# Block-sparse attention loop: masks in 32x32 blocks, a fourth bank in the ring of exponentials, a sum weighed in one piece, a third weight buffer

**Profiler page.** How to read it: one execution, slowest core, us unless ns; L and a number is a source line. 1 busy time by engine, 2 the same in 40 slices (tenths; PEclk the granted TensorE clock), 3 DMA queues, 4 the chain that set the end, 5 groups by cost and what they waited for, 6 DMA issues and landing times. The chain is left out here.

```text
span 3917.3 us, 87847 instructions
## 1 busy us (share of the span) xinstructions
PE 3234.5 (83%) x36196; PEld 1484.2 (38%) x36256; DVE 2819.6 (72%) x4293; ACT 2311.6 (59%) x3868; POOL 1236.0 (32%) x1018
## 2 busy tenths in 40 slices
PE   6999999899867767699988888887995676776799
PEld 1222222266511121156533333333453554554445
DVE  8898899587679999887746667755535667656643
ACT  3888888766554555266532566665645564543565
POOL 1100100055537778545533000001004665452100
PEclk7999999899968788799999999998997676756799
DMA  4101010100010010100045011101000000000100
GB/s 102 28 9 28 20 21 5 37 2 2 11 32 17 17 33 17 35 15 2 13 71 76 10 38 32 27 21 53 1 9 3 4 4 4 4 4 3 31 7 17
DMA packets 136019, 84.34 MB, mean 22 GB/s; under 512 B 92386, under 2 KB 107539, under 8 KB 135491
## 3 DMA queue, kind: packets, MB, share of 16 engines
q1 hardware_dynamic: 132870, 74.45, 8.8%
q0 software_dynamic: 2688, 4.20, 0.7%
q10 hardware_dynamic: 64, 0.07, 0.0%
HBM read 46.97 MB, written 18.33 MB: 17 GB/s over the span
## 5 line engine op out<-in xcount | busy, mean ns | idle before, releaser
L993 DVE TENSOR_REDUCE attn_peak_halves<-attn_ps 128x2 f32<-128x1024 f32 x512 | 601.4, 1218 | 54.8 <-PE attn_ps L824 47.1
L946 ACT ACTIVATE attn_weights<-attn_ps 128x512 f32<-128x512 f32 x1024 | 531.1, 601 | 97.3 <-PE attn_ps L852 97.2
L2991 DVE TENSOR_REDUCE sparse_peak<-sparse_ps 128x4 f32<-128x1024 f32 x256 | 309.6, 1223 | 136.2 <-PE sparse_ps L2617 134.5
L1254 POOL TENSOR_TENSOR moe_hidden<-moe_exact,moe_hidden 128x512 f16<-128x512 f32 x256 | 296.7, 1163 | 331.9 <-ACT moe_hidden L1238 323.4
L3693 POOL TENSOR_TENSOR delta_q<-delta_q,delta_weighted 128x512 f32<-128x512 f32 x240 | 322.2, 1369 | 238.8 <-ACT delta_weighted L4087 238.7
L2844 ACT ACTIVATE sparse_weights<-sparse_ps 128x512 f32<-128x512 f32 (+1 forms) x512 | 272.0, 585 | 173.6 <-PE sparse_ps L2684 87.9
L250 PE MATMUL moe_ps<-moe_xT_halves,moe_w_halves 128*128 128x512 f16 x1536 | 364.0, 384 | 9.3 <-DVE moe_w_halves L1271 5.9
L1789 POOL TENSOR_TENSOR mamba_out_c<-mamba_states,mamba_c_rep 128x1024 f32<-128x1024 f32 x128 | 301.4, 2366 | 167.9 <-DVE mamba_states L1856 136.7
L852 PE MATMUL attn_ps<-attn_q_stack,attn_k_stack 50*128 50x512 f16 x1024 | 321.2, 385 | 27.0 <-ACT attn_weights L946 7.1
L250 PE MATMUL ffn_ps<-ffn_layers,ffn_h_halves 128*128 128x512 f16 x1536 | 334.5, 379 | 3.5 <-ACT ffn_gate L3236 3.5
L1575 PE MATMUL mamba_ps<-mamba_stack,mamba_spread 96*128 96x512 bf16 x512 | 194.0, 482 | 138.8 <-DVE mamba_states L1856 78.3
(11 more groups left out here) (450 smaller groups left out, 6280.9 us busy)
## 6 DMA issues: line engine op xcount, KB each, us to landing
mamba_stack<-mamba_parts SPq DMA_DIRECT2D x96, 128.0 KB, 2.4
sparse_factor<-sp_factor SPq DMA_DIRECT2D x24, 256.0 KB
sp_halves<-sparse_parts SPq DMA_DIRECT2D x8, 512.0 KB, 3.1
ffn_h<-in_h SPq DMA_DIRECT2D x4, 1024.0 KB, 7.8
attn_q_stack<-attn_halves SPq DMA_DIRECT2D x96, 32.0 KB
attn_k_stack<-attn_halves SPq DMA_DIRECT2D x96, 32.0 KB
attn_halves<-attn_hp SPq DMA_DIRECT2D x8, 384.0 KB, 3.1
attn_q_stack<-attn_peak_rows SPq DMA_DIRECT2D x128, 2.0 KB
```

The lines of the kernel that those rows point to most:

```text
L946: act.activation(weights[:, at % 2, h, :], use.slot, ACT.Exp).then_inc(*key_act.one())
L993: dve.tensor_reduce(peak_halves[:, turn % PEAKS, keys, at:at + 2], use.slot, AX_X, ALU.max).then_inc(*score_dve.one())
L1254: pool.tensor_tensor(low, exact_sb[:, i % 3, :], hidden[:, i // EB % 3, i % EB, 0, :], ALU.subtract).then_inc(*hidden_low.one())
L2991: dve.tensor_reduce(peak[:, at % PEAKS, unit // 2, 4 * r:4 * r + 4], use.slot.rearrange("p h (a k) -> p (h a) k", a=2), AX_X, ALU.max).the ...
```

**Old kernel.**

- time, median of 3 runs: 3937.93 us (3936.81 to 3938.05)
- span of the profiled execution: 3917.3 us
- instructions: 87847
- busy: PE, PEld: 3234.5 us (83%), 1484.2 us (38%)
- busy: DVE, ACT, POOL: 2819.6 us (72%), 2311.6 us (59%), 1236.0 us (32%)
- exponentials of the loop (L2844 ACT, x512), begin: 2162.4 to 2656.0 us

**Computes.**

```python
NUM_HEADS, BLOCK, TOPK, WINDOW = 16, 32, 8, 128
block_scores = jax.nn.softmax(imp, axis=-1).sum(axis=2)
_, idx = jax.lax.top_k(block_scores, TOPK)
sel_k = jnp.take_along_axis(kb, gidx, axis=2).reshape(B, nh, TOPK * BLOCK, hd)
sel_v = jnp.take_along_axis(vb, gidx, axis=2).reshape(B, nh, TOPK * BLOCK, hd)
selected_out = _attn(q, sel_k, sel_v)
wmask = (j <= i) & (j > i - WINDOW)
sliding_out = _attn(q, k, v, mask=wmask[None, None])
out = g[..., 0:1] * compressed_out + g[..., 1:2] * selected_out + g[..., 2:3] * sliding_out
out = out.transpose(0, 2, 1, 3).reshape(B, L, H)
return out @ Wo + bo
```

**Patch.**

- `lay_mask` replaces each mask product by four products of a 32x32 diagonal block of the identity, each with its own row strip and column strip. The masks get a second copy, turned by 32 rows, so that the second head of a pair reads other row strips than the first; the copies for key products are turned by two and three strips.
- In the window's steps the scores' masks are laid ahead of both key masks instead of between them.
- Bank 7 joins the ring of key banks when the loop starts; `weigh` takes a bank from that ring and ScalarE's copy frees it. Both steps of a sum are weighed in one go, once in two steps, with the copy right behind it in the schedule.
- The exponentials turn through three weight buffers; the third is the memory of `k_value` and `v_value`, which the loop does not need.
- The `warm` products inside the loop are gone (10 in one step of every round of the first two quads); those after it write a score bank.

```diff
@@ -111,6 +111,10 @@
     def __init__(self, slots):
         self.slots, self.n, self.over = slots, 0, Counter()
         self.before = [None] * len(slots)
+
+    def add(self, slot):
+        self.slots.append(slot)
+        self.before.append(None)
 
     def take(self, by):
         at = self.n % len(self.slots)
@@ -1928,8 +1932,8 @@
         row_step = load("row_step", [P, 2])
         w_out = load("w_out", [P, D])
         select = load("select", [P, 2, 32], F32, dram["head_select"])
-        mask_q = load("mask_q", [P, 4, P], BF16)
-        mask_k = load("mask_k", [P, 4, P], BF16)
+        mask_q = load("mask_q", [P, 2, 4, P], BF16)
+        mask_k = load("mask_k", [P, 2, 4, P], BF16)
         bias_row = sbuf("bias_row", [P, D])
         given.append((bias_row, dram["s_b_out"].broadcast_to([P, D])))
         ident_bf = sbuf("ident_bf", [P, P], BF16)
@@ -1944,8 +1948,8 @@
         sums = sbuf("sums", [P, 2, GROUPS, T])
         weights = sbuf("weights", [P, 2, GROUP, BANK])
         q_value = sbuf("q_value", [P, 2, T])
-        k_value = sbuf("k_value", [P, T])
-        v_value = sbuf("v_value", [P, T])
+        kv_value = sbuf("kv_value", [P, 2, T])
+        k_value, v_value = kv_value[:, 0], kv_value[:, 1]
         parts = sbuf("parts", [P, 2, 2, T], F16)
         means = sbuf("means", [P, 2, BLOCKS])
         mean_rows = sbuf("mean_rows", [P, 2, HEADS * BLOCKS])
@@ -1980,16 +1984,16 @@
         block_inverse_rows = factor[:, 0:HALVES, :]
         numerators = q_value[:].rearrange("p h (a q) -> p h a q", a=2)
         ps = stack.enter_context(nc.psum_tensor("sparse_ps", [P, 8, BANK], F32))
-        out_acc = ps[:, 7, :]
+        weight_slots = [weights[:, 0], weights[:, 1], kv_value[:].rearrange("p n (h q) -> p (n h) q", q=BANK)]
         norm = Norm(net, sbuf, (), xn, xT, known=known)
 
...
...
@@ -2215,11 +2220,12 @@
                             yield "exp", g, half, s, h
                         yield "pair", g, half, s, pair
                         yield from next_score()
-                        if g % GROUPS < 2 and n == 5 and pair == 0:
-                            yield ("warm", 10, *pending)
-                        if pending:
-                            yield ("sum" if pair else "weigh", *pending)
-                    pending = (g, half, s)
+                        if pair == 0 and pending:
+                            yield ("weigh", *pending)
+                            yield ("sum", *pending)
+                            pending = None
+                    if s % 2:
+                        pending = (g, half, s // 2)
                     yield from between(g, n)
             last = B - 1
             yield "invert", last, 0
@@ -2230,12 +2236,12 @@
             yield "spread", last, 0
             yield "numerators", last, 1
             yield "below", last, 1
-            yield "warm", 16, *pending
+            yield "warm", 16, last
             yield "under", last, 1
             yield "scale", last, 0
             yield "blend", last, 0
             yield "project", last, 0
-            yield "warm", 20
+            yield "warm", 20, last
             yield "invert", last, 1
             yield "keep", last, 1
             yield "spread", last, 1
@@ -2252,9 +2258,11 @@
                  "block_power": (key_ring, "act", 1), "block_out": (key_ring, "act", 1), "block_invert": (key_ring, "dve", 1),
                  "block_score": (key_ring, "dve", 1), "lay_scores": (key_ring, "dve", 1),
                  "locate": (key_ring, "dve", 1), "split": (key_ring, "act", 1), "score": (score_ring, "dve", 1),
-                 "turn_peaks": (key_ring, "act", 1), "exp": (key_ring, "act", 1),
+                 "turn_peaks": (key_ring, "act", 1), "exp": (key_ring, "act", 1), "weigh": (key_ring, "act", 1),
                  "numerators": (key_ring, "act", 2), "project": (score_ring, "dve", 1)}
         for piece in schedule():
+            if piece[0] == "widen":
+                key_ring.add(ps[:, 7, :])
             if piece[0] in takes:
                 ring, by, count = takes[piece[0]]
                 uses[piece] = [ring.take(by) for _ in range(count)]
...
@@ -2572,12 +2580,14 @@
                     pe.matmul(use.slot[:, 0:1], top_apart[:].rearrange("g h c j -> g (h c j)"), ones[:],
                               start=True, stop=True).then_inc(*key_full.one())
 
-                def warm(n, *step):
-                    if step:
-                        g, half, s = step
-                        pe.wait_ge(*summed.at(sum_no(g, half, s // 2) - (1 - s % 2)))
+                def warm(n, *batch):
+                    spare = ps[:, 7, :]
+                    if batch:
+                        use = one("project", *batch, 0)
+                        wait_empty(pe, use, score_empty)
+                        spare = use.slot[:, 1, :]
                     for _ in range(n):
-                        pe.matmul(out_acc, ident_bf[:], mask_q[:].rearrange("p a k -> p (a k)"), start=True, stop=True)
+                        pe.matmul(spare, ident_bf[:], mask_q[:, 0].rearrange("p a k -> p (a k)"), start=True, stop=True)
 
                 def lay_scores(b):
                     use = one("lay_scores", b)
@@ -2593,13 +2603,18 @@
                         made = pe.transpose(use.slot[:, tile(j)], chosen_v[:, tile(j)], net.ident[:])
                     made.then_inc(*key_full.one())
 
+                def lay_mask(out, mask, copy, turned, begin, count):
+                    for h in range(GROUP):
+                        at, rows = (h + turned) % GROUP, of_head((h + turned) % GROUP, 32)
+                        pe.matmul(out[of_head(h, 32), :], ident_bf[rows, 32 * at:32 * at + 32],
+                                  mask[rows, copy, begin:begin + count, :].rearrange("p a k -> p (a k)"),
+                                  start=True, stop=False, skip_group_check=True)
+
                 def mask_scores(g, half, unit):
                     use, t = one("score", g, half, unit), TPC * half + unit // 2
                     wait_empty(pe, use, score_empty)
-                    mask = (mask_q[:, 2:4] if t else mask_q[:, 0:2]).rearrange("p a k -> p (a k)")
                     for p in range(2):
-                        pe.matmul(use.slot[:, p, SELECTED:], ident_bf[:], mask, start=True, stop=False,
-                                  skip_group_check=True)
+                        lay_mask(use.slot[:, p, SELECTED:], mask_q, p, p, 2 if t else 0, 2)
 
                 def selected_scores(g, half, unit):
                     quad, slot = g % GROUPS, g // GROUPS % SLOTS
@@ -2668,16 +2683,12 @@
                             near_scores(*unit)
                         return
 
-                    def mask_keys(use):
-                        begin = 0 if first else 1
-                        wait_empty(pe, use, key_empty)
-                        pe.matmul(use.slot[:, begin * P:], ident_bf[:], mask_k[:, begin:, :].rearrange(
-                            "p a q -> p (a q)"), start=True, stop=False, skip_group_check=True)
-
-                    mask_keys(heads[0][0])
+                    begin = 0 if first else 1
                     if unit:
                         mask_scores(*unit)
-                    mask_keys(heads[1][0])
+                    for i, (use, rows) in enumerate(heads):
+                        wait_empty(pe, use, key_empty)
+                        lay_mask(use.slot[:, begin * P:], mask_k, i, 2 + i, begin, 4 - begin)
 
                     def products(keys, queries, count):
                         col = P * (keys + queries - 2 * first + 1)
@@ -2695,34 +2706,34 @@
                     if unit:
                         near_scores(*unit)
 
-                def weigh(g, half, s):
-                    b, head, kind = g // GROUPS, GROUP * (g % GROUPS), s // 2
-                    w = weights[:, step_no(g, half, s) % 2]
-                    pe.wait_ge(*key_act.at(one("exp", g, half, s, GROUP - 1).over))
-                    if s % 2 == 0:
-                        pe.wait_ge(*key_act.at(one("lay" if kind else "split", b, *([1] * kind)).over))
-                        if g or half or kind:
-                            pe.wait_ge(*summed.at(sum_no(g, half, kind) - 1))
-                    if kind == 0:
-                        for h in range(GROUP):
-                            made = pe.matmul(out_acc[32 * h:32 * h + HD + 1, :], p_values[:, b, s, GROUPS * h + g % GROUPS, :],
-                                             w[:, h, :], start=s == 0, stop=s == 1)
-                    else:
-                        first = TPC * half + 2 * (s - 2)
-                        at = first % TPC
-                        for keys, queries, count in ((first, first, 2), (first - 1, first, 1), (first + 1, first + 1, 1)):
-                            if keys < 0:
-                                continue
-                            col, to = P * (keys + queries - 2 * first + 1), P * (at + queries - first)
+                def weigh(g, half, kind):
```

(73 more changed lines are left out.)

**Effect.** Change in run time: -1.7%.

| | before | after |
|---|---|---|
| time, median of 4 runs each | 3937.37 us | 3871.55 us (3863.82 to 3874.34) |
| ratio | | 0.9834, 95% interval 0.9819 to 0.9848 |
| span of the profiled execution | 3917.3 us | 3862.0 us |
| instructions | 87847 | 92355 |
| busy: PE, DVE, ACT | 3234.5, 2819.6, 2311.6 us | 3192.9, 2807.8, 2308.1 us |

The account below looks back on a forecast made before the run. TensorE, closest to its limit, loses time to short waits both ways; with cheaper masks and warm-ups gone, VectorE becomes longest. The loop falls from 495 to some 430 to 440 us, 60 us less: 3878 us, range 3840 to 3918.

Parts of the forecast that it names:

- The time: Whole kernel: 3878 us, range 3840 to 3918; loop some 430 to 440 us instead of 495; faster 0.86, within 0.2% 0.05.
- The way to it: Loop: TensorE needs about 64 to 70 us per 100 of before; VectorE, now longest, ends up about 80 to 85% busy.
- masks side by side: Loop masks: 32x32 blocks sharing neither row nor column strip run together, taking 55 to 85 us off 171 us.
- the warm-ups go: Loop: nearly all of the 10-product warm-ups, 18.7 us of TensorE, are saved.
- lets ScalarE run ahead: Loop: the fourth bank and third weight buffer let ScalarE run ahead; no separate size given.
- Why a bank does it: Loop: key products and their masks wait for exponentials to empty one of only three banks; no size given.
- The clock: Middle of the loop: granted clock of 0.97 read from the profile before; no change of it forecast.
- Weighing in one go: Loop, against the gain: two steps weighed together hold TensorE about 2 us; ScalarE has two 0.6 us exponentials in hand.
- The third weight buffer: Loop: with the fourth bank it lets ScalarE run ahead; no size of its own.
- The other side: Loop: added mask products and weight loads do not overlap, lengthening TensorE 100 us or more; about 4000 us; slower 0.09.

**Why the prediction was right, and why its main cause was the wrong one.**

**The time: right.** 3878 us was forecast with a range of 3840 to 3918; the kernel takes 3871.55, 66 us less where 60 were forecast. The loop was to shrink from 495 to some 430 to 440 us; it went from 493.6 to 429.4.

**The way to it: a premise that missed, and luck in the closeness.** TensorE was to need no more time than VectorE, and VectorE, 80 to 85% busy, was to set the length of the loop. By the prediction's own 70.20 us in 100 those shares give 409 to 434 us, not 430 to 440. And neither came about: TensorE stayed the busiest engine, 355 of the 430 us (83%), and VectorE was busy for 314 (73%). That the sum came within 7 us of the time is in part luck.

**What carries it: wrong in its weight.** The prediction led with TensorE: masks side by side save 55 to 85 us, the warm-ups go, TensorE stops being the longest, and the fourth bank "lets ScalarE run ahead" besides. The main cause is the fourth bank in the ring that the exponentials turn through. (Ratios are to the kernel before as it ran beside each of the others: 3929.84 us for the first two named here.) With that bank taken out of the ring of exponentials and all else as changed, the kernel took 3936.97 us, 1.0025 of the time before: no gain at all. With the 32x32 blocks taken out instead (one full product for each mask), it took 3876.29 us, 0.9861. Built up in one order, by ratios to the kernel before: weighing in one go, three buffers, the masks' new order and no warm-ups in the loop, with full masks and three banks, 0.9957 (17 us less); the fourth bank on top 0.9861 (38 us more); the blocks on top 0.9834 (11 us more, with intervals of 0.9842 to 0.9881 and 0.9819 to 0.9848 that overlap, so the size of that last step is rough). The length of the loop tells the same: 493.6, 487.0, 440.9, 429.4 us, 46 of 64 us by the bank. Each price hangs on what is already there: with the blocks in, the fourth bank is worth 1.0025 - 0.9834, or 75 us (61 in the loop, 490.9 for 429.4); the blocks alone on the kernel before gain 20 us.

**Why a bank does it: right as a wait, too small in the sum.** The prediction said that key products and masks wait for exponentials to empty one of three banks. It did not price it. TensorE takes its pieces in a fixed order, two banks at a time: with three, the second product of a pair cannot start until the first exponential of the pair before has ended, and everything behind it in TensorE's order, scores for VectorE among it, stands too. The weight loads ahead of key masks and key products waited 52.8 + 47.5 = 100 us for exponentials before; with four banks 6.4 + 2.6 + 1.9 = 11 us are left. With the fourth bank kept apart they waited 110 us again. VectorE's wait for scores fell with it, from 132.5 to 85.3 us, and was 129.8 with the bank apart.

**The masks: side by side, as forecast, and most of it off the path.** The forecast was 55 to 85 us less of TensorE's time on masks. A set of masks for two heads' keys and scores takes 0.37 us to the next product by 16 blocks and 0.75 by four full products. One block lasts as long as one full product (286 and 278 ns for 256 columns); the saving is that blocks run together. Busy time of the masks fell from 171 to 130 us in the rows. But 48 of the 256 full products for key masks have no record in the trace before, where their weight loads are all there; at 390 ns each that makes about 190 us before, an estimate, and 60 us saved, as forecast. What was wrong is that this saving was to become a shorter loop. With the fourth bank present, masks by full products instead of blocks take 55 us more over all their runs in the trace and lengthen the loop by 11.5 us only: TensorE's wait for VectorE ahead of the score masks is 28.2 us with them and 49.6 with blocks. The other 22 us are not itemised; the lower clock takes a part that no run separates. The Trainium skill, "TensorE: Matmul & The Clock Gate", section "Measured speedup vs the span model", says that 16 tiles of 32x32 run at once, each adding about 4 ns; the trace agrees, with eight blocks of 256 columns in 0.30 us. The Trainium skill, "TensorEngine Tiling (Array Packing)", section "Restrictions and Gotchas", says that different row tiles cannot access one PSUM bank at the same time. Here four row strips write four partition strips of the same bank. Two full products of 512 columns take 0.59 us where one takes 0.38, or 0.21 us for each further one; by an estimate from that, blocks of 512 columns on four row strips that took turns in a bank would add three times that, 0.63 us, to the first; eight of them, in two banks, took 0.41 us together. The measurement decides, for blocks that write different partitions.

**The clock: missed.** The prediction took 0.97 as given and had no term for a change of it. Blocks lower it. Ahead of the loop the granted clock was 0.72 and 0.79 in two stretches of 32 and 38 us with blocks and 0.89 and 0.87 with full masks there alone, with TensorE busy for nearly the same time, 26.2 and 32.6 us against 25.9 and 32.2; TensorE spent more of those stretches at 1.2 GHz instead of 2.4. In the last 34 us before the first exponential it stood at 1.2 GHz for 27 us with blocks, and for 7 of the last 26 us with full masks; products that are the same in both lasted longer with blocks, 416 for 299 ns and 544 for 419. The stretch from the layer's first normalised tile to its first exponential lasted 224.4 to 224.5 us in all four kernels with blocks in it, and 216.1 to 216.3 in all four with full masks: 8 us given back before the loop begins. In the loop the mean clock was 0.92 with blocks and 0.97 without; with the fourth bank apart 0.89 and 0.95, and there the kernel with blocks was the slower one by 27 us. Of these the profiled executions hold 8 ahead of the loop and 4 in it; that the clock is the reason of all 27 is argued, not shown. With blocks and the loop's warm-up products the mean was 0.96, and no run puts the warm-ups back into the changed kernel, so what their removal costs beside blocks stays open. With full masks restored ahead of the loop alone the 8 us came back in that stretch, but the median, 3870.09 us, did not move measurably.

**Weighing in one go: the wait forecast is there, a loss is not.** The prediction set against its gain that two steps weighed together hold TensorE for about 2 us. ScalarE waits 65 us of the loop ahead of the copy of a sum, some 1 us in each of 63 times, for the two steps that TensorE weighs at a stretch. Even so, the part of the change without bank and blocks was 17 us faster than before. That weighing in one go is the price of the bank, since a sum held across the next step's pairs would keep a bank that those need, is argued from the schedule; no run holds the sum. Which share of the 17 us comes from the warm-ups removed (18.7 us of TensorE) and which from the order of the pieces was not separated.

**The third weight buffer: nothing in the loop.** The prediction named it beside the bank. With two buffers the kernel took 3869.34 us, 0.9851 (0.9831 to 0.9870, which overlaps with the changed kernel's interval), the loop 429.3 us for 429.4: the wait moves from the copy of the sum to the exponential behind it.

**The other side: not near.** The prediction's way to a slower kernel, that blocks and their weight loads run one after another, for about 4000 us, did not happen; eight weight loads of 32x32 took 0.11 us.

**What to carry to other kernels.**

Read a wait for a free buffer on an in-order engine with all that stands behind it: a fourth bank, which ended some 90 us of TensorE's waits, gained 38 us or more, and some 60 us less of TensorE's time on masks, with that bank in place, shortened the loop by 11.5. Count the records of a group before you add up its busy time: the weight loads told here that products were missing. Time taken off an engine that also waits for others comes back as a longer wait, so price it by the wait that ends last, not by its busy rows. And undo parts one by one: here one part carried most of the gain, one was worth nothing in the loop, and one changed its sign with what stood beside it.

**What the runs showed of the hardware that I had not expected.**

Products on 32x32 blocks of the array keep TensorE as busy in the profile as full ones do and yet go with a lower granted clock: 0.72 and 0.79 against 0.89 and 0.87 at 26 of 32 and 32 of 38 us busy, and products beside them that are the same in both kernels last longer, 416 for 299 ns. And blocks in all 16 places of the array ran side by side, four of them into different partitions of each bank.
